# A decoder layer's attention: another order of TensorE's work within a turn, and every fourth head's copy on another engine

### Which function is being tuned?

```python
Q, K, V = (proj(Wq), proj(Wk), proj(Wv))          # 2 x 16 heads x 1024 x 16
scores = jnp.einsum('bhqd,bhkd->bhqk', Q, K) / SCALE
rel_k = pek[idx]                                  # relative terms
scores = scores + jnp.einsum('bhqd,qkd->bhqk', Q, rel_k) / SCALE
scores = jnp.where(causal[None, None], scores, -jnp.inf)
attn = jax.nn.softmax(scores, axis=-1)
out = jnp.einsum('bhqk,bhkd->bhqd', attn, V)
rel_v = pev[idx]                                  # relative values
out = out + jnp.einsum('bhqk,qkd->bhqd', attn, rel_v)
...
x = x + _L0_attn_ref(_layernorm(x), ...)
x = x + _L0_xattn_ref(_layernorm(x), ctx_768, ...)
x = x + _L0_ffn_ref(_layernorm(x), ...)           # 8 experts, top 1
```

### Which lines change?

On TensorE each head's turn now begins with the fold or the turning back, the relative scores and the relative values; then come the transposes, then the scores that belong to the next turn's place in the list, then the values. The values of four heads come in two batches instead of four (the last quad's in two as before, one head later). VectorE leaves bank 0 of every fourth head to ScalarE in steps of six and more blocks. The waits for free copy buffers stand only ahead of the first copy of each quad on each engine. ScalarE copies the relative scores ahead of the transposed probabilities. The relative values themselves stay as they were.

```diff
+        def turned_by_act(st, h, bank):
+
+            return bank == 1 or (STEPS[st][1] >= 5 and h % 4 == 3)
+
+        def first_of_quad(st, h, by_act):
+
+            mine = [h_ for h_ in range(h - h % 4, h + 1)
+                    if any(turned_by_act(st, h_, bank) == by_act for bank, _, _ in banks_of(STEPS[st][1], h_))]
+            return mine[0] == h
+
...
         PAIR_AT = (4, 5, 7, 8, 10, 11, 13, 14)
         QUARTER_AT = (3, 6, 9, 12)
+        VALUES_AT = (1, 2, 5, 7, 8, 10, 13, 15)
...
             def copy_t(st, h):
 
+                waited = False
                 for bank, k0, k1 in banks_of(STEPS[st][1], h):
-                    if bank == 1:
-                        act.wait_ge(s_t[1], uses[1][st * HEADS + h])
-
-                        act.wait_ge(s_av, st * QUADS + h // 4 + 1)
-
-                        act.wait_ge(s_rv, 4 * st + 4)
+                    if turned_by_act(st, h, bank):
+                        if not waited and first_of_quad(st, h, True):
+                            act.wait_ge(s_av, st * QUADS + h // 4 + 1)
+                            act.wait_ge(s_rv, 4 * st + 4)
+                            waited = True
+                        act.wait_ge(s_t[bank], uses[bank][st * HEADS + h])
...
                 for h in range(HEADS):
-                    copy_t(st, h)
                     if h in PAIR_AT and st < LAST:
                         rel_copy(st + 1, PAIR_AT.index(h))
+                    copy_t(st, h)
...
-                    if bank == 0:
+                    if not turned_by_act(st, h, bank):
+                        if first_of_quad(st, h, False):
+                            dve.wait_ge(s_av, st * QUADS + h // 4 + 1)
+                            dve.wait_ge(s_rv, 4 * st + 4)
...
-            def values(st, c, k0, k1):
-
-                if k0 == k1:
-                    return
+            def values(st, c, half_c):
+
                 b, i = STEPS[st]
+                k0, k1 = ((i + 1) * part // 2 for part in (half_c, half_c + 1))
...
-            for n in issued_at(-1):
+            for n in issued_at(-1) + issued_at(0):
                 scores(n)
             for st in range(LAST + 1):
-                blocks = STEPS[st][1] + 1
                 for h in range(HEADS):
-                    for n in issued_at(st * HEADS + h):
-                        scores(n)
-                    transposes(st, h)
+                    if h == 0 and st > 1:
+                        fold_values(st - 2)
+                    if h == 1 and st > 1:
+                        turn_back(st - 2)
                     if h in PAIR_AT and st < LAST:
                         rel_scores(st + 1, PAIR_AT.index(h))
                     if h in QUARTER_AT and st > 0:
                         rel_values(st - 1, QUARTER_AT.index(h))
-                    if h == 0 and st > 1:
-                        fold_values(st - 2)
-                    if h == 1 and st > 1:
-                        turn_back(st - 2)
-                    c, k = h // 4, h % 4
-                    if h in (0, 1) and st > 0:
-                        last = STEPS[st - 1][1] + 1
-
-                        values(st - 1, QUADS - 1, last * h // 2, last * (h + 1) // 2)
-                    if c > 0:
-                        if h == 4:
-                            zero_out(st)
-
-                        values(st, c - 1, blocks * k // 4, blocks * (k + 1) // 4)
+                    transposes(st, h)
+                    for n in issued_at(st * HEADS + h + 1):
+                        scores(n)
+                    if h in VALUES_AT:
+                        c, half_c = VALUES_AT.index(h) // 2 - 1, VALUES_AT.index(h) % 2
+                        if c < 0 and st > 0:
+                            values(st - 1, QUADS - 1, half_c)
+                        elif c >= 0:
+                            if c == 0 and half_c == 0:
+                                zero_out(st)
+                            values(st, c, half_c)
```

More of the change, by code:

```diff
@@ L787, in copy_t @@
             def copy_t(st, h):
+                waited = False
                 for bank, k0, k1 in banks_of(STEPS[st][1], h):
-                    if bank == 1:
-                        act.wait_ge(s_t[1], uses[1][st * HEADS + h])
-                        act.wait_ge(s_av, st * QUADS + h // 4 + 1)
-                        act.wait_ge(s_rv, 4 * st + 4)
+                    if turned_by_act(st, h, bank):
[4 more added lines that the diff above has]
+                        act.wait_ge(s_t[bank], uses[bank][st * HEADS + h])
                         for to, a, z in transposed(st, h, k0, k1):
-                            ins = nc.scalar.copy(to, ps[:, T_BANK + 1, (a - k0) * P:(z - k0) * P].rearrange(
+                            ins = nc.scalar.copy(to, ps[:, T_BANK + bank, (a - k0) * P:(z - k0) * P].rearrange(
                                 "p (k n) -> p k n", n=P))
-                        ins.then_inc(s_tc[1], 1)
+                        ins.then_inc(s_tc[bank], 1)
             def copy_out(st):
@@ L996, in copy_t @@
                 for bank, k0, k1 in banks_of(STEPS[st][1], h):
-                    if bank == 0:
+                    if not turned_by_act(st, h, bank):
+                        if first_of_quad(st, h, False):
+                            dve.wait_ge(s_av, st * QUADS + h // 4 + 1)
+                            dve.wait_ge(s_rv, 4 * st + 4)
                         dve.wait_ge(s_t[0], uses[0][st * HEADS + h])
-                        dve.wait_ge(s_av, st * QUADS + h // 4 + 1)
-                        dve.wait_ge(s_rv, 4 * st + 4)
                         for to, a, z in transposed(st, h, k0, k1):
@@ L1427, in values @@
                                        values_of(b, kb, h), probs, start=False, stop=False, skip_group_check=True)
-                if k1 == i + 1:
+                if half_c == 1:
                     mm.then_inc(s_av, 1)
@@ L1489, in _ @@
                         rel_values(st - 1, QUARTER_AT.index(h))
-                    if h == 0 and st > 1:
-                        fold_values(st - 2)
-                    if h == 1 and st > 1:
-                        turn_back(st - 2)
-                    c, k = h // 4, h % 4
-                    if h in (0, 1) and st > 0:
-                        last = STEPS[st - 1][1] + 1
-                        values(st - 1, QUADS - 1, last * h // 2, last * (h + 1) // 2)
-                    if c > 0:
-                        if h == 4:
-                            zero_out(st)
-                        values(st, c - 1, blocks * k // 4, blocks * (k + 1) // 4)
+                    transposes(st, h)
[9 more added lines that the diff above has]
+                            values(st, c, half_c)
             fold_values(LAST - 1)
-            values(LAST, QUADS - 1, 0, STEPS[LAST][1] + 1)
+            for half_c in range(2):
+                values(LAST, QUADS - 1, half_c)
             turn_back(LAST - 1)
```

### What does the profiler show before the change?

How to read it: one execution, slowest core, us unless ns; L and a number is a source line. 1 busy time by engine, 2 the same in 40 slices (tenths; PEclk the granted TensorE clock), 3 DMA queues, 4 the chain that set the end, 5 groups by cost and what they waited for, 6 DMA issues and landing times.

```text
span 946.1 us, 22082 instructions
## 1 busy us (share of the span) xinstructions
PE 777.6 (82%) x8502; PEld 547.9 (58%) x8502; DVE 576.2 (61%) x1556; ACT 476.5 (50%) x1296; POOL 137.2 (15%) x239
## 2 busy tenths in 40 slices
PE   4577176898989999789999989999668999999464
PEld 2354043565666666456676666677455777777343
DVE  4334014867858777466767758885385677777222
ACT  2143032766757677456767667774015655655000
POOL 2104000011110112021011110100060012212233
PEclk9889579999999999799999999999799999999687
DMA  9837948047465776897567564521638001000232
GB/s 298 302 134 133 182 145 272 22 117 218 134 200 160 209 218 183 155 200 228 171 205 212 160 195 143 168 59 36 238 89 312 12 36 44 27 31 23 98 97 69
DMA packets 108774, 140.29 MB, mean 148 GB/s; under 512 B 8332, under 2 KB 98093, under 8 KB 107776
## 3 DMA queue, kind: packets, MB, share of 16 engines
q1 hardware_dynamic: 100224, 115.13, 39.0%
q0 software_dynamic: 8448, 23.76, 11.3%
HBM read 81.68 MB, written 59.66 MB: 149 GB/s over the span
## 4 chain that ended last, share of the span: by engine, by line
PE 59%; DVE 9%; issue 5%; DMA 5%; ACT 2%; POOL 1%; POOLq 0%; SPq 0%; DVEq 0%; ACTq 0%
PE ps L1406 11%; PE ps L1448 9%; PE ps L1598 7%; PE ps L1426 7%; PE ps L1564 7%; PE ps L1395 7%; PE ps L1298 3%; DVE far L987 3%; DMA bias<-rel 2%; PE ps L1580 2%; DMA xin<-slots 2%; DVE pT L1004 2%; PE ps L1466 1%; PE ps L1676 1%; ACT rel_out L734 1%
## 5 line engine op out<-in xcount | busy, mean ns | idle before, releaser
L784 ACT ACTIVATE prob<-ps,low 128x384 f32<-128x384 f32 (+7 forms) x256 | 190.9, 751 | 45.9 <-DVE low L991 44.5
L1406 PE MATMUL ps<-idf,prob 128*128 128x128 f32 x1152 | 172.8, 278 | 14.5 <-DVE pT L1004 12.2
L1406 PEld LDWEIGHTS ps<-idf,prob 128*128 128x128 f32 x1152 | 134.0, 143 | 54.3 <-issue 42.7
L797 ACT COPY bandT<-ps 128x384 f32<-128x384 f32 (+2 forms) x192 | 87.3, 455 | 70.9 <-PE ps L1406 68.8
L586 POOL DMA_DIRECT2D q<-qparts x96 | 53.5, 565 | 459.0 <-PE ps L1395 430.0
L987 DVE TENSOR_REDUCE far<-ps 128x1 f32<-128x640 f32 (+4 forms) x160 | 88.9, 556 | 48.6 <-PE ps L1395 32.6
L1395 PE MATMUL ps<-k,q 96*128 96x512 bf16 (+3 forms) x384 | 106.8, 337 | 7.4 <-ACT prob L784 5.9
L991 DVE CUSTOM_DVE_ANT_0 ps<-ps,bias,far 128x384 f32<-128x384 f32 x160 | 100.1, 626 | 5.7
L1448 PE MATMUL ps<-bandT,pvt 128*64 128x64 f32 x2688 | 93.9, 226 | 9.1 <-issue 6.0
L1448 PEld LDWEIGHTS ps<-bandT,pvt 128*64 128x64 f32 x2688 | 85.6, 140 | 20.1 <-issue 19.5
L848 ACT ACTIVATE xp<-ps,xlow 128x77 f32<-128x77 f32 x256 | 78.8, 361 | 31.6 <-DVE xlow L1113 31.6
(11 more groups left out here) (161 smaller groups left out, 1035.4 us busy)
## 6 DMA issues: line engine op xcount, KB each, us to landing
bias<-rel SPq DMA_DIRECT2D x48, 768.0 KB, 6.6
rel<-rel_out SPq DMA_DIRECT2D x56, 512.0 KB, 3.8
q<-qparts POOLq DMA_DIRECT2D x96, 64.0 KB, 4.1
slots<-blank SPq DMA_DIRECT2D x1, 4112.0 KB, 14.4
xin<-slots SPq DMA_DIRECT2D x8, 514.0 KB, 3.5
rel<-border POOLq DMA_DIRECT2D x1, 4096.0 KB, 21.0
bias<-rel SPq DMA_DIRECT2D x8, 512.0 KB, 5.2
pvt<-pvrows POOLq DMA_DIRECT2D x3, 1024.0 KB, 7.4
```

The source lines that it names most:

```text
L784: nc.scalar.activation(probs_of(n, 0, (i + 1) * P), score(n), ACT.Exp, bias=low[:, h % 4:h % 4 + 1], scale=-1.0).then_inc(s_exp, 1)
L797: ins = nc.scalar.copy(to, ps[:, T_BANK + 1, (a - k0) * P:(z - k0) * P].rearrange("p (k n) -> p k n", n=P))
L1406: mm = pe.transpose(ps[:, T_BANK + bank, (kb - k0) * P:(kb - k0 + 1) * P], probs_of(n, kb * P, (kb + 1) * P), idf[:, :])
```

### How fast was the old version?

| | before |
|---|---|
| median of 3 executions | 954.18 us |
| profiled execution, its span | 948.1 us, 946.1 us |
| TensorE busy | 777.6 us (82%) |
| VectorE busy | 576.2 us (61%) |
| ScalarE busy | 476.5 us (50%) |
| transposes (L1406), idle before them | 172.8 us, 14.5 us |
| scores (L1395), idle before them | 106.8 us, 7.4 us |
| relative values (L1448) | 93.9 us |
| ScalarE's exponentials (L784), mean of one | 190.9 us, 751 ns |
| ScalarE's copies (L797, L734), means | 455 ns, 567 ns |
| VectorE's copies (L1004), mean | 553 ns |

### What was expected?

TensorE was taken to bound the attention steps, with VectorE just as full at seven and eight blocks. 954 us, less 15 (batches and ScalarE's copies) and 6 (earlier scores), plus 6 (turning back), gave 939 us, range 923 to 954.

### What happened to the run time?

Slower: a run takes 2.3% more time than it did.

| | before | after |
|---|---|---|
| median | 954.43 us | 977.88 us |
| lowest to highest of 4 | 954.04 to 960.06 | 973.51 to 981.06 |
| ratio after to before | | 1.0229, 95% interval 1.0173 to 1.0284 |
| profiled execution, its span | 948.1, 946.1 us | 973.51, 971.5 us |

The change made the kernel slower by 2.3%, about 22 us. The granted clock was 0.933 of full speed in the profiled execution before and 0.932 in the one after, so the clock is not the reason.

What follows compares the result with a forecast made beforehand.

Steps and rivals of the forecast that it cites:

- the sum: Whole kernel, reckoned from TensorE's busy time in the attention steps: 954 - 15 - 6 + 6 gives 939 us.
- 6 to 7 us for the turning back: Turning back ahead of the transposes waits for VectorE's copy and fold: maybe 0.5 us in each of 14 steps, lost.
- Merging two batches saves about 0.2 us: TensorE's batches of values: 66 fewer at 0.2 to 0.3 us, 13 to 20 us; with ScalarE's copies counted as 15.
- 6 us for scores that come a piece earlier: TensorE's scores in the attention steps: coming earlier, they shorten waits in short steps, a gain of 6 us.
- ScalarE's fourth copy: Steps of seven and eight blocks: a fourth of VectorE's copies goes to ScalarE, 0.17 us a head, at most 11 us.
- the three forecast gains: Attention steps: merged batches and ScalarE's copies 15 us together, earlier scores 6 us.
- The other side that was named: Turning back waits 1.5 us in 14 steps, 21 us; delayed exponentials shrink 15 us to 5; about 970 us; slower: chance 0.12.

Runs made afterwards that it cites:

- head of the turn alone: Kernel before with only fold, turning back, relative scores and relative values moved ahead of their turn's transposes on TensorE; 986.98 us, ratio 1.0372.

### Why was the prediction wrong?

It said 939 us (923 to 954) and faster by 1.6%; measured were 977.88 us, slower by 2.3%.

- **The main cause was left out of the sum.** The step that failed is that the prediction looked into VectorE's list for the fold alone and put the pick at nothing. The change puts the relative scores at the head of a turn, ahead of the transposes. They share a PSUM bank with the relative values of the turn before, and may write only when VectorE has multiplied those out (the pick, into `picked`). In VectorE's list that pick stood behind the copy of the same turn's transposed probabilities. So TensorE waited for a copy of 0.69 us and a pick of 0.41 us, with the transposes and one head's scores to do meanwhile: 29.9 us of such waits in the trace after, 7.4 before. With the pick alone put ahead of the copy in the changed kernel the time was 964.81 us (ratio to before 1.0071, against 1.0229 for the change): this place in VectorE's list alone costs about 15 us, good to about 6, and the attention stage in the trace became 13.2 us shorter (521.9 to 508.7). The Trainium skill, page "TensorE: Matmul & The Clock Gate", section "Architectural detail: the array is 16× 32×32, not 1× 128×128", calls ACT and DVE "strict FIFO". The trace agrees: VectorE stood still 0.57 us ahead of the copy, with the relative values finished before it began, and did the pick only behind it.
- **The same cost was seen for the fold.** The prediction took 6 to 7 us for the turning back, since VectorE must copy before it adds the fold. The wait was there, and twice as large: it grew from 1.5 to 14.6 us. In time it cost less than forecast: with pick and fold both ahead of the copy the kernel took 959.24 us (ratio 1.0027), so the fold's share is 0.4%, about 4 us, and hardly clear of noise. The pick stands behind the same copy, and comes four times a step and not once.
- **"Merging two batches saves about 0.2 us", 66 times, brought nothing.** The prediction saw 0.2 us without a weight load before each batch, and added 0.1 for its other side. The work did shrink by nearly what it said: over the attention stage TensorE was busy 449.3 us instead of 460.7, 11.4 less, where 13 to 20 were forecast. But the prediction took this work for time, because it took the pace from averages of busy time. With two larger batches alone in the kernel before the time was 963.84 us, 0.8% slower. Four small batches gave each turn about the same work. Two large ones leave half of the turns without values, and there the transposes wait for VectorE's copy out of its PSUM bank (12.2 us in all before, 24.3 with the two batches), while in the full turns VectorE waits for scores (0.98 us in one of them). The stage grew by 9.7 us, though TensorE was busy 8.7 us less in it.
- **"6 us for scores that come a piece earlier" did not appear.** The scores now stand right behind the transposes of the turn before. In steps of five or more blocks they wait there for the exponential of the next head; their wait rose from 5.9 to 9.2 us. No run changed this part alone, so what it gave or cost stays open.
- **ScalarE's fourth copy** was given up to 11 us, and most of it discounted. It was not run alone either. With everything but the move to the head of the turn kept, the kernel took 961.49 us (ratio 1.0064, 1.0031 to 1.0098), and with the move kept but pick and fold ahead of VectorE's copy 959.24 (ratio 1.0027): the three forecast gains together (batches, earlier scores, ScalarE's copies) come to nothing, or slightly less.
- **The other side that was named** (waits of 1.5 us at the turning back in 14 steps, and exponentials delayed by ScalarE) had nearly the right time, 970 us, but that is luck: the waits at the turning back were 14.6 us and not 21, none over 1.3 us, and cost about 4 us of time, the scores' waits for exponentials rose by only 3.3 us, and the pick was missing. It was the right kind of wait in the wrong place.

The move itself is what costs. With fold, turning back, relative scores and relative values ahead of the transposes as the only change to the kernel before, it took 986.98 us, 3.7% slower, with 18.5 us of waits for the pick and 23.7 for ScalarE's copies of the relative scores. About a third of that slowdown is not waiting: of 34.2 us more in the attention stage, 11.5 are busy time of TensorE, whose cause no run shows.

### What carries over to other kernels?

When work is moved forward on one engine, go through the list of every engine that releases it: what it waits for must not stand behind something that needs the work it was moved ahead of. Reordering the helper's list here took back 19 of 22 us and moved no work between engines. Where two engines pass one buffer back and forth in every turn, equal turns can be worth more than fewer, larger ones: here the larger batches alone cost 0.8%, though they spared TensorE 8.7 us of work. And of the pair that shares a bank here, moving one back moved the wait to the other: with the relative scores alone put back behind the transposes the kernel took 978.73 us, as slow as with the whole change.

### What did the runs show of the hardware?

Going over from full-width work to the values' tiles of 17 columns costs TensorE a little time. Starts and lengths, in us, from the kernel with two batches alone, where relative scores stand ahead of the values, and from the kernel after, where scores do:

```profile
249.25 0.38 PE L1299 MATMUL ps<-p,q 96*128 96x256 bf16 x2
...
249.56 0.13 PEld L1426 LDWEIGHTS ps<-pT,v_b 128*17 128x17 f32 x8 [0.21 <-issue]
249.56 0.41 PE L1426 MATMUL ps<-pT,v_b 128*17 128x128 f32 x8
...
250.56 0.55 PE L1396 MATMUL ps<-k,q 96*128 96x512 bf16 x2
...
250.95 0.93 PE L1407 MATMUL ps<-idf,prob 128*128 128x128 f32 x7
```

```profile
251.36 0.54 PE L1406 MATMUL ps<-k,q 96*128 96x512 bf16 x2
...
251.83 0.13 PEld L1436 LDWEIGHTS ps<-pT,v_b 128*17 128x17 f32 x8 [0.37 <-issue]
251.83 0.41 PE L1436 MATMUL ps<-pT,v_b 128*17 128x128 f32 x8
...
252.83 0.39 PE L1309 MATMUL ps<-p,q 96*128 96x256 bf16 x2
...
253.06 0.93 PE L1417 MATMUL ps<-idf,prob 128*128 128x128 f32 x7
```

The gap in the weight loads ahead of the values is 0.21 us in the one and 0.37 us in the other. That does not mean that the second costs more. From the start of the scores to what follows them it is 0.39 us where full-width transposes follow (250.56 to 250.95) and 0.47 where values do (251.36 to 251.83). From the start of the relative scores it is 0.23 and 0.31 us (252.83 to 253.06, 249.25 to 249.56). It is 0.08 us more in both, so the values cost the same wherever they stand, and the longer gap goes with the longer matmuls of the scores (0.54 us against 0.38). The Trainium skill, page "TensorEngine Tiling (Array Packing)", section "Key Properties", says that a change of tiling mode drains the engine; the 0.08 us more ahead of the values agree with it.

A second thing is the spread between executions. Outside the attention stage these kernels do nearly the same work. It took 446.3, 449.6 and 448.5 us in the three profiled executions with a granted clock of 0.932 or 0.933 (before, after, head of the turn alone), and 452.4 to 455.8 us in the five with 0.921 to 0.924.
